# 23 of the first head's 36 row maxima taken in the query stage, through one PSUM bank

### What is the reference?

```python
# per sequence: x is 4096 x 4096; 32 heads; nope 64, rope 64, value 128; latent rank 256
q = rmsnorm(x @ wq_a.T) @ wq_b.T                # 32 heads x 128
q_pe = apply_rope(deinterleave(q_pe), cos, sin) # q_pe * cos + rotate_half(q_pe) * sin
kv = rmsnorm(ckv) @ wkv_b.T                     # k_nope and v of each head
scores = einsum('bqhd,bkhd->bhqk', q_full, k_full) * scale   # causal mask
attn = softmax(scores)                          # needs the maximum of each row
out = einsum('bhqk,bkhd->bqhd', attn, v) @ wo.T
x = layernorm(x + out)
# then a low-rank FFN with a top-16 gate over 64 experts, and a second layernorm
```

### Which lines change?

`EARLY` names, for a query head n, a maximum that is taken ahead of the head's matmuls and one that is taken behind them. So the maxima 0 to 22 of head 0 are found beside the query heads 19 to 31, all through one bank, `s1e`; the other 13 stay behind the barrier with the two banks. On VectorE the first maximum of n stands ahead of the rotary sum of head n - 1 and the second behind it, and the product with the cosine of head n now follows both; before, the product of head n preceded the sum of head n - 1. The first four tiles' maxima are split by GpSimd ahead of its product of n = 27 and turned by TensorE at n = 32. The first memsets of VectorE move ahead of the query heads. Four small buffers (`mt`, `masked`) get addresses that are free in both stages.

```diff
@@ -264,7 +264,7 @@
     p.update(psum(nc, [(f"psO{i}", (128, 1024), F32) for i in range(3)]
                   + [("psX", (128, 1024), BF16), ("psP", (128, 512), BF16)]))
     p.update(psum(nc, [("psC0", (128, 1024), F32), ("psC1", (128, 1024), F32),
-                       ("psC2", (128, 1024), F32)]))
+                       ("psC2", (128, 1024), F32), ("s1e", (128, 512), F32)]))
     p.update(psum(nc, [("s1_0", (128, 512), F32), ("s1_1", (128, 512), F32),
                        ("s2_0", (128, 512), F32), ("s2_1", (128, 512), F32), ("s2_2", (128, 512), F32),
                        ("s2_3", (128, 512), F32), ("pv", (128, 512), F32), ("wk", (128, 512), F32)]))
...
@@ -305,6 +305,16 @@
            25: "k", 29: "v", 31: "v", 33: "k"}
 
 
+EARLY = {19: (0, None), 20: (None, 1), 21: (2, None), 22: (3, 4), 23: (5, 6), 24: (7, 8), 25: (9, 10), 26: (11, 12),
+         27: (13, 14), 28: (15, 16), 29: (17, 18), 30: (19, 20), 31: (21, 22)}
+NE = 23
+
+
+def s1_bank(v, n):
+
+    return v["p"]["s1e"] if n < NE else v["p"][f"s1_{n % 2}"]
+
+
 def work_units():
 
 
...
@@ -312,7 +322,7 @@
     order = []
     for b in range(8):
         order += [((-1, 16 + 2 * b), "k", b), ((-1, 17 + 2 * b), "v", b)]
-    order.append(((-1, 35), "m", 0))
+    order.append(((-1, 32), "m", 0))
     order += [((-1, 36 + b), "k", 8 + b) for b in range(4)]
     nk, nv = 12, 8
     for h in range(H + 1):
...
@@ -475,6 +485,11 @@
     pool.wait_ge(s["coso"], 32)
     for n in range(H):
         r = slice(64, 128) if n % 2 == 0 else slice(0, 64)
+        if n == 27:
+            pool.wait_ge(s["q_rope"], n)
+            pool.wait_ge(s["kinit_d"], 1)
+            pool_parts(pool, v, s, 0, 0)
+            pool.wait_ge(s["m_lo"], 1)
         pool.wait_ge(s["q_pe"], n + 1)
         if n >= 2:
             pool.wait_ge(s["q_ready"], n - 1)
...
@@ -487,8 +502,7 @@
         pool.tensor_copy(v["K"][i][r, :], v["kpe"][r, :]).then_inc(s["kinit_p"], 1)
     pool.dma_start(v["wo"][0], d["wo_r"][0]).then_inc(s["wo0"], 16)
     pool.wait_ge(s["kinit_p"], 4)
-    for q in range(2):
-        pool_parts(pool, v, s, 0, q)
+    pool_parts(pool, v, s, 0, 1)
     for h in range(H):
         for t in ORDER:
             if h + 1 < H and t == ORDER[3]:
...
@@ -646,11 +660,16 @@
 
     t, g = SLOTS[u]
     n = h * NS + u
-    if n >= 2:
+    if n < NE:
+        pe.wait_ge(s["kinit_k"], 2)
+        pe.wait_ge(s["q_ready"], 17)
+        if n >= 1:
+            pe.wait_ge(s["mx"], n)
+    else:
         pe.wait_ge(s["mx"], n - 1)
     if FRESH[u]:
         pe.wait_ge(s["k_ev"], 2 * (8 * (h // 2) + g + 1))
-    pe.matmul(v["p"][f"s1_{n % 2}"][:], v["Q"][:, h * 1024 + t * 128:h * 1024 + t * 128 + 128],
+    pe.matmul(s1_bank(v, n)[:], v["Q"][:, h * 1024 + t * 128:h * 1024 + t * 128 + 128],
               v["K"][h % 6][:, g * 512:(g + 1) * 512], start=True, stop=True).then_inc(s["s1"], 1)
 
 
...
@@ -756,6 +775,9 @@
     pe.wait_ge(s["kv_cn"], BLOCKS[NSETS - 3])
     pe.wait_ge(s["kv_kp"], NSETS - 2)
     for n in range(H + 1):
+        first, second = EARLY.get(n, (None, None))
+        if first is not None:
+            pe_maxima(pe, v, s, 0, first)
         if n < H:
             acc = p[f"psC{(n + 2) % 3}"]
             pe.wait_ge(s[f"wqb{n // 8}"], 16)
...
@@ -771,6 +793,8 @@
             mm.then_inc(s["q_mm"], 1)
         if n < 2:
             pe_latents(pe, v, s, NSETS - 2 + n)
+        if second is not None:
+            pe_maxima(pe, v, s, 0, second)
         for unit in WORK.get((-1, n), []):
             if n == 16:
                 pe.wait_ge(s["wkvb"], 32)
...
@@ -780,10 +804,11 @@
 
     pe.wait_ge(s["kinit_k"], 2)
     for t in ORDER:
-        for g in range(t + 1):
-            pe_maxima(pe, v, s, 0, LAST[t] - t + g)
+        for u in range(max(NE, LAST[t] - t), LAST[t] + 1):
+            pe_maxima(pe, v, s, 0, u)
         for unit in WORK.get((-1, 32 + POS[t]), []):
-            pe_work(pe, v, s, unit)
+            if unit[0] == "k":
+                pe_work(pe, v, s, unit)
     pe.wait_ge(s["kinit_p"], 4)
     pe.wait_ge(s["nm"], 32)
     for h in range(H + 1):
...
@@ -1127,12 +1152,31 @@
                               v["lnwq"].rearrange("p c -> p c ()").broadcast_to((128, 8, 128)),
                               op=ALU.mult).then_inc(s["x_ev"], 1)
 
+    for i in range(2):
+        dve.memset(v["pm"][i], -3.0e38)
+    dve.memset(v["mt"][0], 0.0)
+    dve.memset(v["mt"][1], 0.0).then_inc(s["kinit_d"], 1)
+    dve.wait_ge(s["kinit_d"], 1)
     dve.wait_ge(s["coso"], 32)
     for n in range(H + 1):
+        first, second = EARLY.get(n, (None, None))
+        if first is not None:
+            dve_maxima(dve, v, s, 0, first)
         if n in (6, 8):
             dve.wait_ge(s["tk_ev"], NSETS)
             r = slice(64, 128) if n == 6 else slice(0, 64)
             dve.tensor_copy(v["K"][n // 8][r, :], v["kpe"][r, :]).then_inc(s["kinit_k"], 1)
+        if n >= 1:
+            h = QHEADS[n - 1]
+            r = slice(64, 128) if h % 2 == 0 else slice(0, 64)
+            dve.wait_ge(s["q_rope"], n)
+            dve.wait_ge(s["q_a"], n)
+            dve.tensor_tensor(v["Q"][r, h * 1024:(h + 1) * 1024], v["a_scr"][r],
+                              v["b_scr"][r], op=ALU.add).then_inc(s["q_ready"], 1)
+        if second is not None:
+            dve_maxima(dve, v, s, 0, second)
+            if second == LAST[ORDER[3]] + 1:
+                dve_rows(dve, v, s, 0, 0)
         if n < H:
             r = slice(64, 128) if n % 2 == 0 else slice(0, 64)
             dve.wait_ge(s["q_pe"], n + 1)
...
@@ -1140,29 +1184,14 @@
                 dve.wait_ge(s["q_ready"], n - 1)
             dve.tensor_tensor(v["a_scr"][r], p[f"psC{(n + 2) % 3}"][r, :], v["cos_o"][r],
                               op=ALU.mult).then_inc(s["q_a"], 1)
-        if n >= 1:
-            h = QHEADS[n - 1]
-            r = slice(64, 128) if h % 2 == 0 else slice(0, 64)
-            dve.wait_ge(s["q_rope"], n)
-            dve.wait_ge(s["q_a"], n)
-            dve.tensor_tensor(v["Q"][r, h * 1024:(h + 1) * 1024], v["a_scr"][r],
-                              v["b_scr"][r], op=ALU.add).then_inc(s["q_ready"], 1)
+    dve_turned(dve, v, s, ("m", 0, None))
     stage_end(dve, s, 1)
 
-    for i in range(2):
-        dve.memset(v["pm"][i], -3.0e38)
     for i in range(2):
         ms = dve.memset(v["Vx"][i].rearrange("p (k w) -> p k w", w=VSTRIDE)[:, :, 128:129], 1.0)
     ms.then_inc(s["kinit_d"], 1)
-    dve.memset(v["mt"][0], 0.0)
-    dve.memset(v["mt"][1], 0.0).then_inc(s["kinit_d"], 1)
-    dve.wait_ge(s["kinit_d"], 2)
-    for u in range(NS):
+    for u in range(NE, NS):
         dve_maxima(dve, v, s, 0, u)
-        if u == LAST[ORDER[3]]:
-            dve_rows(dve, v, s, 0, 0)
-        if u == LAST[ORDER[3]] + 1:
-            dve_turned(dve, v, s, ("m", 0, None))
     for h in range(H + 1):
         for i in range(NS if h < H else STEP):
             if h + 1 < H:
...
@@ -1262,10 +1291,10 @@
         dve.wait_ge(s["m_red"], 2 * h - 2)
     top = pm[:, t * 8 + g:t * 8 + g + 1]
     if g == t:
-        dve.tensor_tensor_reduce(v["masked"][POS[t] % 2], v["p"][f"s1_{n % 2}"][:], v["amask"], 1.0, -3.0e38,
+        dve.tensor_tensor_reduce(v["masked"][POS[t] % 2], s1_bank(v, n)[:], v["amask"], 1.0, -3.0e38,
                                  op0=ALU.add, op1=ALU.max, accum_out=top).then_inc(s["mx"], 1)
     else:
-        dve.reduce_max(top, v["p"][f"s1_{n % 2}"][:], axis=AX).then_inc(s["mx"], 1)
+        dve.reduce_max(top, s1_bank(v, n)[:], axis=AX).then_inc(s["mx"], 1)
 
 
 def dve_rows(dve, v, s, h, q):
```

More of the change, by code:

```diff
@@ L228, in layout @@
     v["att_tm"] = m("att_tm", 4 * KB, 2 * KB)
-    v["mt"] = [m(f"mt{q}", 6 * KB + 256 * q, 256) for q in range(2)]
+    v["mt"] = [m(f"mt{q}", 203 * KB + 512 + 256 * q, 256) for q in range(2)]
     v["mrow"] = [m(f"mrow{q}", 200 * KB + 512 + 256 * q, 256) for q in range(2)]
     v["pick"] = m("pick_sb", 202 * KB + 512, 1 * KB)
-    v["masked"] = [m(f"masked{i}", (16 + i) * KB, 1 * KB) for i in range(2)]
+    v["masked"] = [m("masked0", 201 * KB, 1 * KB), m("masked1", 205 * KB + 544, 1 * KB)]
     v["pm"] = [m(f"pm{i}", 3 * KB + 256 * i, 256, F32) for i in range(2)]
```

### Where does the old version spend its time?

How to read it: one execution, slowest core, us unless ns; L and a number is a source line. 1 busy time by engine, 2 the same in 40 slices (tenths; PEclk the granted TensorE clock), 3 DMA queues, 4 the chain that set the end, 5 groups by cost and what they waited for, 6 DMA issues and landing times.

```text
span 2197.5 us, 56670 instructions; the slowest of 8 cores (2185.4 to 2197.5 us)
## 1 busy us (share of the span) xinstructions
PE 2053.3 (93%) x19131; PEld 1292.8 (59%) x19464; DVE 1233.1 (56%) x2670; ACT 1109.0 (50%) x2047; POOL 266.5 (12%) x1073
## 2 busy tenths in 40 slices
PE   4699999859999999999999999999899999999995
PEld 1355664416777777777777777777544444444552
DVE  0022229767788888787888887888111111114576
ACT  0112228837878778888788887887300000001453
POOL 3000116440010011010010100110011110000000
PEclk9899999969999999999999999999999999999998
DMA  9989889010000000000000000000366666555023
GB/s 150 167 141 146 133 140 169 14 23 7 10 12 10 10 12 9 10 10 10 12 10 10 12 10 10 12 10 10 70 144 134 134 134 122 115 115 97 39 116 153
DMA packets 70816, 145.69 MB, mean 66 GB/s; under 512 B 38544, under 2 KB 46096, under 8 KB 63504
## 3 DMA queue, kind: packets, MB, share of 16 engines
q0 software_dynamic: 21664, 99.76, 27.1%
q1 hardware_dynamic: 48880, 42.29, 6.6%
HBM read 216.61 MB, written 16.78 MB: 106 GB/s over the span
## 4 chain that ended last, share of the span: by engine, by line
PE 85%; another core or an unknown queue 4%; issue 3%; DMA 2%; ACT 2%; DVE 1%; POOL 1%; ACTq 0%; POOLq 0%; SPq 0%; DVEq 0%
PE psE L846 19%; PE pv L708 13%; PE s L687 12%; PE s L653 9%; PE wk L634 6%; PE psO L603 6%; PE s L669 5%; PE psC L768 3%; PE psO L568 3%; PE wk L625 3%; PE psZ L878 3%; PE psY L915 2%; PE s L683 1%; DMA xg<-xn_r 1%
## 5 line engine op out<-in xcount | busy, mean ns | idle before, releaser
L1268 DVE TENSOR_REDUCE pm<-s 128x1 f32<-128x512 f32 x896 | 615.3, 689 | 182.0 <-PE s L653 171.3
L1054 ACT ACTIVATE P<-s 128x512 bf16<-128x512 f32 x1152 | 595.6, 603 | 70.7 <-PE s L687 65.4
L846 PE MATMUL psE<-wo,Q 128*128 128x512 bf16 x2006 | 441.9, 380 | 7.5 <-SPq L385 3.9
L653 PE MATMUL s<-K,Q 128*128 128x512 bf16 x903 | 346.3, 384 | 18.0 <-POOLq L385 10.0
L708 PE MATMUL pv<-Vx,P 128*128 128x129 bf16 x4608 | 357.4, 219 | 5.8 <-POOL P L501 0.6
L846 PEld LDWEIGHTS psE<-wo,Q 128*128 128x128 bf16 x2048 | 200.6, 98 | 247.4 <-issue 8.0
L708 PEld LDWEIGHTS pv<-Vx,P 128*128 128x128 bf16 x4608 | 302.4, 97 | 70.6 <-issue 3.0
L687 PE MATMUL s<-Q,K 128*128 128x128 bf16 (+3 forms) x4608 | 341.7, 215 | 2.0 <-issue 0.2
L687 PEld LDWEIGHTS s<-Q,K 128*128 128x128 bf16 x4608 | 282.1, 98 | 84.2 <-issue 51.3
L1189 DVE TENSOR_TENSOR x<-psE,xres 128x512 bf16<-128x512 f32 x64 | 44.3, 692 | 357.9 <-PE psE L846 357.9
L1061 ACT ACTIVATE mv<-mv,consts 128x1 f32<-128x1 f32 x8 | 2.4, 295 | 446.3 <-DVE mv L1315 446.3
(11 more groups left out here) (122 smaller groups left out, 1869.8 us busy)
## 6 DMA issues: line engine op xcount, KB each, us to landing
wo<-wo_r POOLq DMA_DIRECT2D x32, 1024.0 KB, 8.5
xg<-xn_r POOLq DMA_DIRECT2D x32, 768.0 KB, 13.6
xres<-x_own SPq DMA_DIRECT2D x16, 1024.0 KB, 10.2
out<-x SPq DMA_DIRECT2D x32, 512.0 KB, 3.1
wqa<-wqa_r POOLq DMA_DIRECT2D x8, 1024.0 KB, 46.2
wqb<-wqb_r POOLq DMA_DIRECT2D x4, 2048.0 KB, 25.7
own<-xo_r POOLq DMA_DIRECT2D x5, 1024.0 KB, 18.2
A<-A_r POOLq DMA_DIRECT2D x32, 128.0 KB, 8.4
```

What stands on the lines that cost most here:

```text
L653: pe.matmul(v["p"][f"s1_{n % 2}"][:], v["Q"][:, h * 1024 + t * 128:h * 1024 + t * 128 + 128], v["K"][h % 6][:, g * 512:(g + 1) * 512], sta ...
L846: mm = pe.matmul(v["p"][f"psE{t}"][:], v["Q"][:, h * 1024 + t * 128:h * 1024 + t * 128 + 128], v["wo"][k % 3][:, j * 512:(j + 1) * 512], s ...
L1054: act.activation(v["P"][n % RING], v["p"][f"s2_{n % STEP}"][:], AF.Exp, scale=SOFTMAX_SCALE).then_inc(s["ex"], 1)
L1268: dve.reduce_max(top, v["p"][f"s1_{n % 2}"][:], axis=AX).then_inc(s["mx"], 1)
```

### How long did it take before?

| what | before |
|---|---|
| median of three runs | 2202.01 us |
| the profiled execution's own time | 2199.01 us |
| its span on the slowest core (the cores lie between 2185.4 and 2197.5) | 2197.5 us |
| busy share of the span: TensorE, VectorE, ScalarE, GpSimd | 93%, 56%, 50%, 12% |
| query heads 0 to 31: first and last weight load | 325.8 to 453.4 us |
| one row maximum over 128 x 512 on VectorE (mean) | 0.69 us |
| granted TensorE clock, 433.5 to 454.0 us | 1.00 |
| granted TensorE clock, 464.4 to 494.0 us | 0.53 |
| granted TensorE clock, 494.0 to 524.0 us | 0.89 |

### Did it help?

Run time stayed within half a per cent, down by 0.31%.

With the change the kernel takes 2195.79 us, median of seven runs; the kernel before takes 2202.99 us in the same comparison. The ratio is 0.9969 with a 95% interval from 0.9959 to 0.9979, so 6.8 us less (4.6 to 9.0). Two executions of the kernel before and one of the changed kernel were slow, with a lower granted clock on some cores; they are in the medians, and the ratio is that of the fast ones. The forecast was 2189.6 us, 12.4 less, with a range of 2184 to 2197.

A forecast was written before the change was run, and what follows sets the result against it. The prediction took TensorE to set the pace where the change acts. Its terms, -22.0 + 1.7 + 9.1 - 1.2 = -12.4 us, gave 2189.6 us, range 2184 to 2197.

The forecast's parts named there:

- Behind the barrier: Barrier to attention: GpSimd's copies (14.55 us) alone hold TensorE, 13 maxima end by 11 us; start after 14.8, not 36.8: minus 22.0.
- The low clock at the start of attention: First attention matmuls: TensorE idles just before and starts at the low clock; 1.7 us allowed.
- The loop of the single bank: Query heads with early maxima: next head's first maximum waits for VectorE's second; 5.15 us a head, nine intervals stretch by 0.9.
- the one over two heads through GpSimd's product and the sum: Query stage: evictions 2.2, product 2.12, sum 1.24, maximum 0.75, hand-overs and matmuls 3.94 us; again 5.1 a head.
- The start of the loop: Heads 19 to 22, where early maxima begin: only 0.9 us for lone matmuls, the steady interval beginning at once.
- four lone matmuls: Early-maximum matmuls in heads 19 to 22, adding 0.9 us; with the nine stretched intervals, plus 9.1.
- The sum alone takes 1.22 us: VectorE's sum in the query stage: 1.97 us beside GpSimd's multiplication, 1.22 alone, as it will be behind the product.
- The end of the stage: End of the query stage: last sum ends 1.4 us sooner after its head, copying turned maxima adds 0.2: minus 1.2.

### Why was the prediction right in its direction and its gain nearly twice too large?

The kernel got 6.8 us faster (ratio 0.9969, interval 0.9959 to 0.9979). The forecast was 12.4 us faster, with 2195.8 us inside its range. The main cause of the gain is that 23 of the 36 maxima and the turn of the first four tiles' maxima left the stretch from the barrier to the first attention matmul, which fell from 37.2 to 14.9 us. The query heads gave back 16.1 of these 22.3 us, and the main cause of that is the single PSUM bank: with a second bank for the early maxima, taken from the query heads' third pair, and the same order of work on every engine, the kernel took 2180.99 us, 0.9904 of the kernel before, the query heads 22 to 31 took 39.4 us instead of 49.4, and only 2.5 us were given back in all the heads.

**Behind the barrier: minus 22.0 forecast, minus 22.3 measured.** The step was that GpSimd's 14.55 us of copies alone would hold TensorE, since the 13 maxima left, at about 0.8 us each, would end by 11 us. The end was right; attention starts 14.94 us behind the copies' start on every core. The 11 us were not. On the slowest core the 13 reductions took 0.77 us each from start to start, but the first began only 4.1 us behind the copies' start, since the matmuls of two key blocks go ahead of the first maximum, and on six of the eight cores TensorE's own work ended 14.62 us behind it. The two paths are nearly level, so it is luck that the sum did not suffer. The forecast also did not say what the 37.2 us had been made of. With the kernel before and only the turn of the maxima moved behind the rest, so that TensorE no longer stood 7.8 us waiting for GpSimd in the middle, the stretch fell to 30.5 us and the kernel took 2194.68 us, ratio 0.9965. So 6.7 of the 22.3 us needed no early maxima, and moving that one unit brings as much as the whole change did.

**The low clock at the start of attention: plus 1.7 allowed, nothing measured.** The stretch from the first shift matmul to the output projection is 1072.5 us before and 1072.4 after. The kernel before also began attention at the low clock: its first four shift matmuls took 0.61 us at a granted clock of 0.50 on six of the eight cores and 0.39 us at 1.00 on two, and in the changed kernel it was seven cores and one. So nothing was to be charged.

**The loop of the single bank: 5.15 us a head forecast, 5.36 measured.** The prediction found both loops, the one through the bank and the one over two heads through GpSimd's product and the sum. The second is the one that binds: 10.67 us for two heads. It was put at two times 5.1 because two hand-overs were left out and two put too short: 0.18 us from GpSimd's end to the sum, 0.15 from the last matmul to ScalarE, then 0.34 instead of 0.22 from the early matmul to the head's first one, 0.14 instead of 0.1 from the reduction to TensorE. Eight such intervals made 1.7 us more than forecast, and the first, from head 22 to 23, took 6.46 us, 1.3 more.

**The start of the loop: the step that failed.** The forecast gave four lone matmuls 0.9 us for the heads 19 to 22 and let the steady interval begin at once. Heads 17 to 22 took 4.6 us more than before. Of these 3.6 are the bank's, for with two banks they took 1.0 more. The reading that fits the trace: TensorE had run ahead of VectorE and GpSimd, and when the bank ties them together, this lead is lost in one stall. On the slowest core TensorE stood 3.13 us for the second maximum of head 20, and 16 matmuls behind it ran at a mean clock of 0.72, 5.30 us in place of 3.61. Five of the eight cores had the fall of the clock (12.7 to 13.3 us from head 19 to 21), three had not (10.7). With two banks this stretch takes 8.4 us, against 8.5 in the kernel before, and all eight cores are within 0.2 us.

VectorE's lag (it is one head behind since its copies of K) is not what makes the stall, but it makes it longer. With the old order of VectorE up to head 18, and so no lag, TensorE still stood 2.2 us, the stretch took 11.1 us, and the time was 0.9965 of the kernel before, no different from the changed kernel. In the changed kernel the three cores on which VectorE had caught up stood 1.9 us and took 23.0 us for heads 17 to 22, the five others 2.8 to 3.1 and 26.6 to 27.2 us. Whether the longer wait is what lets the clock fall stays open: in the kernel with the old order it fell on two cores of eight behind waits of 2.2 and 2.3 us, and not on the six others behind 2.2.

Together, 11.3 us were lost in heads 22 to 31 where 8.1 were forecast, and 4.6 in heads 17 to 22 where 0.9 were. (The two terms add up to 9.0 and not to the 9.1 of the forecast.)

**The sum alone takes 1.22 us: right.** In the changed kernel's slowest core all sums from head 18 on take 1.22 us. This agrees with a rule of the Trainium skill, page "SBUF — State Buffer", section "Who interferes with whom": a VectorE instruction with two SBUF inputs contends with a GpSimd instruction that reads SBUF. The sum has two such inputs and takes 1.97 us when it begins beside the product, while the product with the cosine, one of whose inputs is in PSUM, takes 1.22 to 1.23 us beside it in every kernel.

**The new order in the heads without maxima: not foreseen, and free by luck.** The prediction reckoned with it only from head 19 on. With the order changed alone, heads 0 to 16 take 57.8 us instead of 56.3, because VectorE falls a head behind at its copies of K and its sums then run beside GpSimd's products (2.09 us). On seven of the eight cores of the kernel before, TensorE waits 0.6 to 2.8 us at head 17 for the weights of keys and values, and the loss goes there: that kernel takes 0.9998 of the time before. On three of these cores the clock also fell behind this wait in the kernel before (0.79 or 0.80 from head 16 to 17, 1.6 us more than the wait on each), and with the new order it did not.

**The end of the stage: minus 1.2 forecast, nothing measured.** The last sum does end 0.9 us sooner after its head. But the barrier opens 5.7 to 5.8 us after GpSimd's last product in all six kernels, and VectorE only waits longer for it, 4.28 us instead of 3.38.

The sum of the terms as measured: -22.3 behind the barrier, +11.3 in heads 22 to 31, +4.6 in heads 17 to 22, +0.3 in heads 0 to 17, 0 at the barrier, -0.2 in attention: -6.3 us in the profiled executions, beside 6.8 us less in the timed runs. The misses did not all go one way: the 1.7 us allowed for the clock, which were not needed, made up for the 1.2 that did not come at the end of the stage.

What stays open: it was not tried how few early maxima would do once the turn no longer waits for GpSimd. An earlier start of GpSimd's copies alone should bring little of the 14.9 us that are left, by an estimate from the rows at most some 0.3 us on six cores, since TensorE's own work there ends 14.62 us behind the barrier. Why GpSimd's end of stage takes 5.75 us was not tried either.

### What carries over to other kernels?

When work of a later stage is slid in between, count the buffers that it passes through before its engine time: here the reductions fitted into VectorE's time, and one bank instead of two cost 14 us of the 21 that the move brings with two. Trace the loop that a single buffer closes over all engines with its hand-overs, and charge once more the lead that the leading engine loses when the loop closes. The Trainium skill, page "Perfetto Trace Analysis", section "Matmuls", advises that independent groups of matmuls go through different PSUM banks in turn; the two kernels with one and with two banks agree, 49.4 against 39.4 us for nine heads.

Before moving work out of a stage, look for a wait in its middle: the one unit that stood behind GpSimd's copies was worth 6.7 us by a change of place.

### What did the runs show of the hardware that was not expected?

- TensorE's clock fell where the loop of the single bank closed, and not on every core. On the slowest core TensorE was busy 1.93 of 5.00 us at clock 1.00 from 408.5 to 413.5 us, and in the next 6 us the clock was 0.72 on average. Five cores of eight had it, at the same head, each behind an idle time of TensorE of 2.8 to 3.1 us. On the three cores with 1.9 us it stayed at 1.00.
- A two-input sum on VectorE took 1.22, 1.97 or up to 3.03 us, by how much of GpSimd's 2.12 us product was left at its start. GpSimd's product of head 19 in the changed kernel took 2.99 us; the sum had begun 0.22 us ahead of it.
- The barrier opened 5.7 to 5.8 us behind the end of GpSimd's last product in all six kernels, whether VectorE had been waiting for it 3.4 or 4.3 us.
